# Attention scores on 64-row halves of the array, exponent scores 12 steps behind the maxima

### What is the reference?

```python
Q, K, V = split(q @ Wq), split(kv @ Wk), split(kv @ Wv)   # 16 heads, DH = 8
attn = jnp.einsum('bhqd,bhkd->bhqk', Q, K) / math.sqrt(DH)
ctx = jnp.einsum('bhqk,bhkd->bhqd', jax.nn.softmax(attn, axis=-1), V)
```

### What was edited?

Each matmul of scores reads only the 48 rows of its head (50 with the two of the maximum), at row 0 or at row 64; `QS` is one copy without zeros, and its clearing is dropped. Within a step the two matmuls of the maxima and the two of the exponent scores alternate, and the two streams use opposite halves of the rows. Both waits (for the reduction and for the exponential) now stand before the first of the four. The exponent scores run 12 steps behind the maxima, and the copies of the attention's raw result move to steps 6 and 14. The rows of the maximum move to each half, so the parts of the maximum are stored in another order.

```diff
@@ -22,13 +22,13 @@
 NTERM = 6
 ROWS = D0 * NTERM
 NTILE = H0 // 2
-SROWS = 64 + ROWS
-
 MROWS = 2
+EROWS = ROWS + MROWS
 UNITS = 16
 PV_LAG = 2
 NPROB = 8
-LAG = 8
+LAG = 12
+RAW_AT = LAG + 8 + PV_LAG - UNITS
 SLOTS = 4
 
 
@@ -68,10 +68,10 @@
     parts = [sb(f"parts{s}", [128, 2, NPART, T], BF16) for s in range(2)] * 2
     rest = sb("rest", [128, 2, T], F32)
     KS = [sb(f"KS{s}", [128, NTILE, T], BF16) for s in range(SLOTS)]
-    QS = [sb(f"QS{s}", [128, 2, NTILE, T], BF16) for s in range(SLOTS)]
+    QS = [sb(f"QS{s}", [128, NTILE, T], BF16) for s in range(SLOTS)]
     VA = [sb(f"VA{s}", [128, NQB, H0, 32], F32) for s in range(SLOTS)]
     mx = sb("mx", [128, NQB, H0], F32)
-    mparts = sb("mparts", [128, NQB, MROWS, H0], BF16)
+    mparts = sb("mparts", [128, NQB, 2, MROWS, NTILE], BF16)
     mT = [sb(f"mT{s}", [32, T], BF16) for s in range(2)] * 2
     prob = [sb(f"prob{s}", [128, 2, T], F32) for s in range(NPROB)]
     raw = [sb(f"raw{s}", [128, 4, T], F32) for s in range(2)] * 2
@@ -137,31 +137,38 @@
 
 
     def cunit(u):
-        return (u % 4) // 2, u // 4, u % 2
+
+        return (u % 4) // 2, u // 4, 1 - u % 2
 
     def tensor(pe):
         def run(p):
             for s in range(UNITS):
-                if p["b"]:
-                    b = p["b"]
+                b = p["b"]
+                cur, u = stream(p, s)
+                if b:
                     if s == 0:
                         pe.wait_ge(stack_in[b.slot], b.use * STACK_IN + STACK_IN)
-                    qb, tp, hh = unit(s)
                     need(pe, max_done, b.n * UNITS + s - 1)
-                    for a in range(2):
-                        last = nc.tensor.matmul(SM[hh][:, a * T:(a + 1) * T], QS[b.slot][0:SROWS, hh, 2 * tp + a, qb * 128:(qb + 1) * 128],
-                                                KS[b.slot][0:SROWS, 2 * tp + a, :], start=True, stop=True)
-                    last.then_inc(smax_ready, 1)
-                cur, u = stream(p, s)
                 if cur:
-                    kb, tp, hh = cunit(u)
                     if u == 0:
                         pe.wait_ge(m_in[cur.slot], cur.use * M_IN + M_IN)
                     need(pe, exp_done, cur.n * UNITS + u - 1)
-                    for a in range(2):
-                        last = nc.tensor.matmul(SC[hh][:, a * T:(a + 1) * T], KS[cur.slot][0:SROWS + MROWS, 2 * tp + a, kb * 128:(kb + 1) * 128],
-                                                QS[cur.slot][0:SROWS + MROWS, hh, 2 * tp + a, :], start=True, stop=True)
-                    last.then_inc(scores_ready, 1)
+
+                for a in range(2):
+                    if b:
+                        qb, tp, hh = unit(s)
+                        rows = slice(64 * hh, 64 * hh + ROWS)
+                        m = nc.tensor.matmul(SM[s % 2][:, a * T:(a + 1) * T], QS[b.slot][rows, 2 * tp + a, qb * 128:(qb + 1) * 128],
+                                             KS[b.slot][rows, 2 * tp + a, :], start=True, stop=True)
+                        if a == 1:
+                            m.then_inc(smax_ready, 1)
+                    if cur:
+                        kb, tp, hh = cunit(u)
+                        rows = slice(64 * hh, 64 * hh + EROWS)
+                        m = nc.tensor.matmul(SC[u % 2][:, a * T:(a + 1) * T], KS[cur.slot][rows, 2 * tp + a, kb * 128:(kb + 1) * 128],
+                                             QS[cur.slot][rows, 2 * tp + a, :], start=True, stop=True)
+                        if a == 1:
+                            m.then_inc(scores_ready, 1)
                 prev, u = stream(p, s - PV_LAG)
                 if prev and u % 2 == 1:
 
@@ -174,7 +181,7 @@
                     for j in range(4):
                         hh, a = j // 2, j % 2
                         last = nc.tensor.matmul(VB[tp // 2][32 * j:32 * j + 32, (tp % 2) * T:(tp % 2 + 1) * T],
-                                                VA[prev.slot][:, kb, 2 * tp + a + NTILE * hh, :], prob[(u - 1 + hh) % NPROB][:, a, :],
+                                                VA[prev.slot][:, kb, 2 * tp + a + NTILE * hh, :], prob[(u - hh) % NPROB][:, a, :],
                                                 start=(kb == 0), stop=(kb == 1))
                     last.then_inc(pv_done, 2)
                 a_ = p["a"]
@@ -189,7 +196,7 @@
                     pe.wait_ge(mparts_ready, h.n + 1)
                     need(pe, va_ready, h.n + (3 if p["l"] else 2 if p["b"] else 1))
                     for qb in range(NQB):
-                        last = nc.tensor.transpose(m1b[0:32, qb * 128:(qb + 1) * 128], mparts[:, qb, :, :], ident_b[:, :])
+                        last = nc.tensor.transpose(m1b[0:32, qb * 128:(qb + 1) * 128], mparts[:, qb, :, :, :].rearrange("p h m t -> p (h m t)"), ident_b[:, :])
                     last.then_inc(mT_psum, 1)
                 if s == 6 and a_:
                     pe.wait_ge(normed, a_.n + 1)
@@ -212,18 +219,9 @@
         iterations(pe, run)
 
     def scalar(act):
-        def clear_queries():
-
-            for k in range(SLOTS):
-                q = QS[k][:, :, :, :].rearrange("p h t q -> p (h t q)").bitcast(F32)
-                nc.scalar.activation(q, zero[:, :, 0].broadcast_to((128, NTILE * T)), ACT.Copy).then_inc(stack_set, 1)
-
         def run(p):
             if p["x"]:
                 x = p["x"]
-                if isinstance(x.n, int) and x.n == 1:
-                    act.wait_ge(const_set, 3)
-                    clear_queries()
                 need(act, pos_added, x.n - 1)
                 act.dma_start(xin[x.slot][:, :, :], W["x_ctx"][bass.ds(x.n, 1), :, :, :].rearrange("o c w t -> (o c) w t")).then_inc(x_in[x.slot], 16)
             for s in range(UNITS):
@@ -233,8 +231,8 @@
                     need(act, pv_done, cur.n * UNITS + u - NPROB + 1 + u % 2)
                     nc.scalar.activation(prob[u % NPROB][:, :, :].rearrange("p a t -> p (a t)"), SC[u % 2][:, :], ACT.Exp,
                                          scale=1.0 / math.sqrt(D0)).then_inc(exp_done, 1)
-                if s in (PV_LAG, LAG + PV_LAG) and p["t"]:
-                    t, half_ = p["t"], s // LAG
+                if s in (RAW_AT, RAW_AT + 8) and p["t"]:
+                    t, half_ = p["t"], (s - RAW_AT) // 8
                     act.wait_ge(pv_done, t.n * UNITS + 8 * half_ + 8)
                     if half_ == 0:
                         need(act, raw_out[(t.slot + 2) % SLOTS], (t.use + (t.slot + 2) // SLOTS) * RAW_OUT)
@@ -249,10 +247,10 @@
 
                     h = p["h"]
                     act.wait_ge(mT_ready, h.n + 1)
-                    for part in range(MROWS):
-                        row = SROWS + part
-                        act.dma_start(QS[h.slot][row:row + 1, :, :, :].rearrange("o h t q -> o (h t q)"),
-                                      mT[h.slot][H0 * part:H0 * part + H0, :]).then_inc(m_in[h.slot], 16)
+                    for hh in range(2):
+                        row = 64 * hh + ROWS
+                        act.dma_start(QS[h.slot][row:row + MROWS, :, :].rearrange("m t q -> m (t q)"),
+                                      mT[h.slot][16 * hh:16 * hh + 16, :]).then_inc(m_in[h.slot], 16)
                 a = p["a"]
                 if s == 7 and a:
                     act.wait_ge(channels_ready, a.n + 1)
@@ -318,9 +316,10 @@
                     b = p["b"]
                     dve.wait_ge(max_done, b.n * UNITS + UNITS)
                     need(dve, mT_psum, b.n)
-                    nc.vector.tensor_copy(mparts[:, :, 0, :], mx[:, :, :]).then_inc(mhigh_done, 1)
+                    mh = mx[:, :, :].rearrange("p q (h t) -> p q h t", h=2)
+                    nc.vector.tensor_copy(mparts[:, :, :, 0, :], mh).then_inc(mhigh_done, 1)
                     dve.wait_ge(mhigh_done, b.n + 1)
-                    nc.vector.tensor_tensor(mparts[:, :, 1, :], mx[:, :, :], mparts[:, :, 0, :], ALU.subtract).then_inc(mparts_ready, 1)
+                    nc.vector.tensor_tensor(mparts[:, :, :, 1, :], mh, mparts[:, :, :, 0, :], ALU.subtract).then_inc(mparts_ready, 1)
         iterations(dve, run, then)
 
     def gpsimd(pool):
@@ -369,12 +368,12 @@
                 sp.wait_ge(stack_out[l.slot], l.use * STACK_OUT + STACK_OUT)
                 need(sp, scores_ready, l.n * UNITS - (SLOTS - 1) * UNITS)
                 if isinstance(l.n, int) and l.n < SLOTS:
-                    sp.wait_ge(stack_set, 2 * SLOTS)
+                    sp.wait_ge(stack_set, SLOTS)
                 for w in range(2):
                     view = scr["stack"][l.slot, w].rearrange("(hh t d) m q -> hh (d m) t q", hh=2, d=D0)
                     for hh in range(2):
                         rows = slice(64 * hh, 64 * hh + ROWS)
-                        dst = KS[l.slot][rows, :, :] if w else QS[l.slot][rows, hh, :, :]
+                        dst = (KS if w else QS)[l.slot][rows, :, :]
                         sp.dma_start(dst, view[hh]).then_inc(stack_in[l.slot], 16)
             if t:
 
```

(4 more changed lines are left out.)

### What does the profiler show before the change?

One profiled execution on the slowest core, in us unless ns is written; L12 is line 12 of the kernel. 1 busy time (PEld: TensorE's weight loads), 2 busy tenths in 40 slices (PEclk: granted clock), 3 DMA queues, 4 the chain that ended last, 5 costly groups with the idle time before them and its releaser, 6 DMA issues. The chain is left out here.

```text
span 779.2 us, 11901 instructions
## 1 busy us (share of the span) xinstructions
PE 624.0 (80%) x3792; PEld 369.4 (47%) x3792; DVE 570.2 (73%) x1153; ACT 328.6 (42%) x607; POOL 279.8 (36%) x295
## 2 busy tenths in 40 slices
PE   0468999999999998687787797979787998865544
PEld 0334555555555443233354464646465655553333
DVE  7288888888888873475438787988978798787721
ACT  4215777776777778222221233324132332222122
POOL 2323223232232100323136463655647463542200
PEclk9768999999999999799978898999898799886676
DMA  7454555556555525544205605151511414040000
GB/s 218 121 133 116 154 145 164 171 145 166 134 162 149 137 71 160 179 123 139 74 21 133 141 9 122 43 121 42 122 42 44 106 38 112 4 118 28 0 14 13
DMA packets 84978, 80.56 MB, mean 103 GB/s; under 512 B 10688, under 2 KB 74560, under 8 KB 84928
## 3 DMA queue, kind: packets, MB, share of 16 engines
q1 hardware_dynamic: 79424, 73.38, 35.7%
q10 hardware_dynamic: 5504, 6.56, 2.8%
HBM read 48.19 MB, written 31.46 MB: 102 GB/s over the span
## 5 line engine op out<-in xcount | busy, mean ns | idle before, releaser
L294 DVE TENSOR_REDUCE mx<-bank 128x2 f32<-128x512 f32 x256 | 167.1, 684 | 39.8 <-PE bank L152 34.9
L234 ACT ACTIVATE prob<-bank 128x512 f32<-128x512 f32 x256 | 148.2, 599 | 66.4 <-PE bank L162 63.2
L152 PE MATMUL bank<-KS,QS 112*128 112x256 bf16 x512 | 102.8, 285 | 11.3 <-DVE mx L294 7.8
L162 PE MATMUL bank<-QS,KS 114*128 114x256 bf16 x512 | 97.9, 274 | 3.9 <-ACT prob L234 2.3
L853 POOL TENSOR_TENSOR g_xm<-g_z,g_xa 128x256 f32<-128x256 f32 x80 | 59.1, 763 | 92.0 <-DVE g_z L1197 92.0
L176 PE MATMUL bank<-prob,VA 128*32 128x256 f32 x1024 | 81.8, 391 | 0.4 <-ACT prob L234 0.4
L867 POOL TENSOR_TENSOR g_a<-g_vbc,g_k 128x1016 f32<-128x1016 f32 x32 | 79.6, 2489 | 2.4 <-DMA g_vbc<-v_scratch 2.4
L1211 DVE TENSOR_TENSOR_SCAN g_S<-bank,g_a 128x256 f32<-128x256 f32 x128 | 77.8, 670 | 1.1
L152 PEld LDWEIGHTS bank<-KS,QS 112*128 112x128 bf16 x512 | 38.3, 100 | 72.7 <-DVE mx L294 36.2
L344 POOL TENSOR_TENSOR parts<-rest,zero 128x512 bf16<-128x512 f32 x16 | 16.6, 1038 | 123.3 <-DVE rest L315 123.3
L162 PEld LDWEIGHTS bank<-QS,KS 114*128 114x128 bf16 x512 | 47.7, 98 | 18.7 <-ACT prob L234 9.5
(11 more groups left out here) (148 smaller groups left out, 1144.3 us busy)
## 6 DMA issues: line engine op xcount, KB each, us to landing
g_vbc<-v_scratch SPq DMA_DIRECT2D x32, 512.0 KB, 6.5
raw_scratch<-raw SPq DMA_DIRECT2D x16, 512.0 KB, 2.7
stack_scratch<-parts SPq DMA_DIRECT2D x32, 192.0 KB, 2.3
QS<-stack_scratch SPq DMA_DIRECT2D x32, 192.0 KB, 3.4
KS<-stack_scratch SPq DMA_DIRECT2D x32, 192.0 KB, 4.4
xin<-in_x_ctx ACTq DMA_DIRECT2D x16, 256.0 KB, 2.8
stack_scratch<-parts SPq DMA_DIRECT2D x32, 128.0 KB, 2.1
q_scratch<-qkvT SPq DMA_DIRECT2D x16, 128.0 KB, 2.4
```

Source lines behind the costliest of these rows:

```text
L152: last = nc.tensor.matmul(SM[hh][:, a * T:(a + 1) * T], QS[b.slot][0:SROWS, hh, 2 * tp + a, qb * 128:(qb + 1) * 128], KS[b.slot][0:SROWS, ...
L162: last = nc.tensor.matmul(SC[hh][:, a * T:(a + 1) * T], KS[cur.slot][0:SROWS + MROWS, 2 * tp + a, kb * 128:(kb + 1) * 128], QS[cur.slot][0 ...
L234: nc.scalar.activation(prob[u % NPROB][:, :, :].rearrange("p a t -> p (a t)"), SC[u % 2][:, :], ACT.Exp, scale=1.0 / math.sqrt(D0)).then_i ...
L294: nc.vector.tensor_reduce(mx[:, qb, NTILE * hh + 2 * tp:NTILE * hh + 2 * tp + 2], SM[hh][:, :].rearrange("p (a t) -> p a t", a=2), AX_X, A ...
```

### How fast was the old version?

| what | value |
|---|---|
| median of 3 executions | 781.28 us (774.36 to 786.92) |
| the profiled execution | 781.01 us, span 779.2 us |
| TensorE matmul busy | 624.0 us (80% of the span) |
| VectorE busy | 570.2 us (73%) |
| ScalarE busy | 328.6 us (42%) |
| GpSimd busy | 279.8 us (36%) |

### Faster or slower?

Run time went up by 1.8%.

The changed kernel takes 794.43 us in the median of four executions (788.09 to 797.38), the kernel before, timed beside it, 778.47 us. The ratio is 1.018 with a 95% interval of 1.013 to 1.023: slower, where 764 us was forecast. The profiled execution took 792.88 us.

What follows compares the result with a forecast made beforehand. The prediction took TensorE to pace the attention's plain steps, with VectorE setting the pace after the change. From 781 us it took 19 us of VectorE's wait and added 2 us for the longer end: 764 us, range 750 to 781.

Steps and rivals of the forecast that it cites:

- The overlap: Attention's score matmuls: maxima and exponent scores on opposite row halves run together, a pair of groups nearer 0.25 than 0.45 us.
- the sum: Whole kernel: 781 us, less 19 us of VectorE's wait, plus 2 us for the longer end, giving 764 us.
- the clock's fall: TensorE in the attention: the prediction read a granted clock of 1.00 from 70 to 230 us and counted no fall.
- The gain itself: VectorE's wait for the maxima's matmuls in the attention: 28 us over the phase, two thirds of it to go, 19 us.
- strongest way to the other side: Attention: halves do not overlap, the maxima's second matmul waits 0.11 us more, reductions start later; with the longer end, 796 us.
- The longer lag: End of the attention: four more exponent-only steps, about 0.55 us each, costing 2 us.

### Why was the prediction wrong?

The forecast was 764 us and the time was 794, 1.8% above the kernel before (interval 1.3 to 2.3%).

**The overlap came.** The prediction had two matmuls on opposite halves of the rows run at once, so that a pair of score groups takes nearer 0.25 than 0.45 us. At the full clock the four matmuls of a step start at 103.22, 103.22, 103.34 and 103.34 us, and the pair's array time is then about 0.24 us. Two plain steps took 1.40 us there (103.22 to 104.62), close to VectorE's 1.37 us for two reductions, which was forecast to set the pace. The Trainium skill says that different tiles of the array can load and multiply in parallel (TensorEngine Tiling (Array Packing), Key Properties); the trace agrees with those starts.

**The main cause of the loss: TensorE's clock.** This is the step that failed first: the sum took durations from a stretch at a granted clock of 1.00 and put the clock's fall at nothing, without a reason. In the changed kernel the clock from 70 to 230 us was 0.85 in the mean, switching between 2.4 and 1.2 GHz; at the lower level the probability products, which the change did not touch, took 1.08 us for 0.64. Inside the changed kernel the one steady batch without a fall took 15.6 us, and seven batches at a mean clock of 0.90 took 17.1 us each, against 16.4 in the kernel before: without the falls it is the quicker of the two, with them the slower. With the score matmuls merely repeated in four of 16 steps, where TensorE had waited, the clock stood at 1.00 from 82 us to the end of the attention in the traced execution, the last reduction started at 294.5 us in place of 306.1 and the last exponential at 314.5 in place of 330.4: the falls cost at least 12 to 16 us of the attention, since the repeats take time too. The kernel before has 294.1 and 311.3. The changed kernel without repeats was never seen at the full clock for a whole execution.

**What the clock fell on.** In the change the first fall of the steady part followed 5 us in which TensorE waited for VectorE by turns and was busy 3.92 us; yet the stretch from 90 to 95 us, just as busy, was followed by none. But with the two streams put on the same half, one behind the other and each behind its own wait, TensorE's record has no idle time for 80 us and the clock stood at 0.50 all through them, with one reduction in 1.63 us against 1.03 at the full clock. The 112 and 114 rows of before, in as many columns, held it at 1.00, and with those rows kept the lag of 12 left it at 0.99 (90 to 250 us). So the zero rows that the change took out went along with the full clock. They are not the whole of it: in that same trace the matmuls of 48 and 50 rows had held 1.00 from 90 to 160 us, and what decides the level stays open. The Trainium skill says that the clock gate follows how busy the engine has lately been (TensorE: Matmul & The Clock Gate, Part 1: The HAM clock gate). The dip after the waits agrees; that busy stretch at 0.50 shows that the profile's busy time is not the whole of it.

**The gain itself was sized too large.** The prediction put VectorE's wait for the maxima at 28 us over the phase and let two thirds of it go, 19 us. With the lag set back to 8 and the halves, the alternation and the joint waits kept, three batches ran at a clock of 1.00. They took 47.0 us with 3.7 us of this wait, where three batches of the kernel before took 48.8 us with 5.4. So about a third of the wait went, not two thirds; over the 16 batches that is an estimate of 10 us (1.8 x 16 / 3) in place of 19. Where the clock was held by repeated pairs, their own time left less: 160 reductions in 160 us against 158 of before.

**The order is a second cost.** The prediction named, as its strongest way to the other side, that the maxima's second matmul would stand behind one more score matmul, on the condition that nothing overlaps, and gave 796 us. With that order and the joint waits put into the kernel before, its zero rows kept and hence no overlap, at a clock of 1.00 from 90 to 250 us, the time was 792.9 us (ratio 1.010 to 1.020); with the lag of 12 as well it was 792.1 us (1.004 to 1.015). That is near the 796 us, but not by the forecast mechanism, which put all of the delay into the steady pace: with lag 8 ten batches at a clock of 1.00 took 165.4 us against 163.5, an estimate of 3 us over the 16 batches, and where the other 9 come from is not shown. In the change the halves overlap, so that mechanism is not the loss by itself: giving the maxima and the exponents separate waits again, without holding the clock, left 791.5 us (1.007 to 1.019). Only with both, separate waits in twelve steps and repeated pairs in four, did the time come down to 783.8 us (1.002 to 1.010). No version was faster than before.

**The longer lag was rightly held small.** The prediction gave 2 us for four more exponent-only steps. At the full clock the stretch from the last reduction to the last exponential was 20.0 us (294.5 to 314.5) against 17.2 before, 2.8 us more. Setting the lag back to 8 in the changed kernel gave 799.0 us, so it is not what costs.

How the loss divides between the clock and the order in a timed execution stays open: the two were not found to add up, and the executions of one kernel lie far apart, by 7 to 32 us where the score matmuls use half the rows and by 12 us in the kernel before. The part behind the attention differs as well: from the recurrent block's first mixing to the end the traces took 387.8 us in the change, 390.5 before and 395.9 with the repeated pairs. The batches of the changed kernel, 15.6 us at the full clock (one batch) and 17.1 at 0.90 (the mean of seven), are the clearest measure of the larger part.

### What carries over to other kernels?

Work that looks wasted on TensorE, here multiplications by zero rows, can go along with its full clock; before taking it out, ask what the engine will do instead, and price the step at the lower level of the clock too. Read the granted clock of the stretch first when an operation that was not touched has become slower, and compare the two kernels over stretches at the same clock: here the change was quicker there and slower as a whole. When packing removes time from an engine that waits for others by turns, the gain is bounded by what the other engine's wait really ends on, and joining two waits in front of one group can spend part of it.

### What did the runs show that was not expected?

A TensorE with no idle time in its record can stay at half clock: 80 us at 0.50 with matmuls of 48 and 50 rows, where 112 and 114 rows ran at 1.00; and yet the same kernel had run at 1.00 just before, from 90 to 160 us. Adding work shortened a stretch: with 896 more instructions than the change, the attention's last exponential came 15.9 us earlier. And issuing every pair twice took 86.2 us for 80 reductions at a clock of 1.00, 17.2 us a batch against 16.4 in the kernel before, whose four score matmuls of a step take the array as long (0.45 us) as those four overlapped pairs; no run here shows why.
